# Four banks for attention scores and three for the products of the maxima, instead of three and four

### Which function is being tuned?

```python
# x: [1, 512, 512], ctx: [1, 8192, 512]; 16 heads, HEAD_DIM = 32
q, k, v = layernorm(x) @ Wq + bq, ctx @ Wk + bk, ctx @ Wv + bv   # split in heads
scores = einsum('bhqd,bhkd->bhqk', q, k) / sqrt(HEAD_DIM)
attn = softmax(scores, axis=-1)
x = x + einsum('bhqk,bhkd->bhqd', attn, v).reshape(B, S, D) @ Wo + bo
```

### What was edited?

The constants go from three score banks and four unit banks to four and three. The banks are numbered anew: scores rotate over banks 4 to 7, units over banks 0 to 2. As 64 is no multiple of three, a unit's bank now depends on its head too. The last head has no units beside it and keeps five banks for scores, and the bank of the denominators' sums is again the one that unit 36 of its head holds.

```diff
-BANKS, UNIT_BANKS = 3, 4
+BANKS, UNIT_BANKS = 4, 3
...
-        score = bank[4:7]
-        pass1 = [bank[7], bank[0], bank[1], bank[2]]
+        score = bank[4:8]
+        pass1 = bank[0:3]
         out_ps = bank[3]
-        last_score = score + pass1[0:2]
-        sum_bank, acc = pass1[2], bank[4:8]
+        last_score = score + pass1[0:1]
+        sum_bank, acc = pass1[1], bank[4:8]
...
+        def unit_bank(h, n):
+            return pass1[(UNITS * h + n) % UNIT_BANKS]
+
         def den_bank(h):
 
-            return pass1[UNIT_BANKS - 1] if h >= H - 2 else pass1[DEN_UNIT % UNIT_BANKS]
+            return pass1[UNIT_BANKS - 1] if h >= H - 2 else unit_bank(h + 2, DEN_UNIT)
...
-                pe.matmul(pass1[n % UNIT_BANKS][:, :], qs[0:KS, h % 3, t * P:(t + 1) * P],
+                pe.matmul(unit_bank(h, n)[:, :], qs[0:KS, h % 3, t * P:(t + 1) * P],
                           keys[0:KS, u, c * 512:(c + 1) * 512], start=True, stop=True).then_inc(p1_ready, 1)
...
-                dve.tensor_reduce(parts[:, n % C, n // C:n // C + 1], pass1[n % UNIT_BANKS][:, :], AX.X, ALU.max).then_inc(part_done, 1)
+                dve.tensor_reduce(parts[:, n % C, n // C:n // C + 1], unit_bank(h, n)[:, :], AX.X, ALU.max).then_inc(part_done, 1)
```

### Where does the old version spend its time?

How to read it: one execution, slowest core, us unless ns; L and a number is a source line. 1 busy time by engine, 2 the same in 40 slices (tenths; PEclk the granted TensorE clock), 3 DMA queues, 4 the chain that set the end, 5 groups by cost and what they waited for, 6 DMA issues and landing times.

```text
span 1383.4 us, 19809 instructions
## 1 busy us (share of the span) xinstructions
PE 1348.6 (97%) x7388; PEld 900.1 (65%) x7388; DVE 887.4 (64%) x1367; ACT 701.8 (51%) x1279; POOL 806.4 (58%) x260
## 2 busy tenths in 40 slices
PE   9999999999989999999999999999999997889999
PEld 7678888888855555555555655555555543668787
DVE  5333333434368878788787878878787813568572
ACT  4222222222246667677666767766676785342420
POOL 4000000000019999999999999999999994352341
PEclk9999999999999999999999999999999998999999
DMA  6586666666557988988898889889888765430130
GB/s 232 160 263 189 209 195 203 198 200 202 167 161 173 224 194 197 205 203 200 195 216 187 203 198 210 202 194 218 189 201 191 172 142 127 146 122 2 33 120 31
DMA packets 112064, 244.61 MB, mean 177 GB/s; under 512 B 18757, under 2 KB 51825, under 8 KB 96622
## 3 DMA queue, kind: packets, MB, share of 16 engines
q1 hardware_dynamic: 100750, 161.72, 39.2%
q0 software_dynamic: 11232, 81.79, 29.4%
HBM read 101.34 MB, written 53.63 MB: 112 GB/s over the span
## 4 chain that ended last, share of the span: by engine, by line
PE 62%; DVE 3%; DMA 2%; ACT 1%; SPq 1%; issue 1%; POOL 0%; DVEq 0%; POOLq 0%
PE bank L767 18%; PE bank L780 16%; PE bank L752 16%; PE bank L1368 7%; PE bank L803 1%; PE bank L807 1%; PE bank L852 1%; DVE parts L898 1%; DVE o_part L1557 1%; DMA qs<-low 1%; PE bank L1235 1%; DMA dma_sum<-denominators 1%; DVE rec L1580 0%; SPq L667 0%; ACT keys L1403 0%
## 5 line engine op out<-in xcount | busy, mean ns | idle before, releaser
L982 POOL TENSOR_TENSOR pool_sum<-prob,pool_sum 128x2048 f32<-128x2048 f32 x141 | 675.3, 4790 | 400.5 <-PE bank L780 391.6
L898 DVE TENSOR_REDUCE parts<-bank 128x1 f32<-128x512 f32 x952 | 580.4, 681 | 131.6 <-PE bank L752 130.2
L1018 ACT ACTIVATE prob<-bank 128x512 f32<-128x512 f32 x896 | 455.1, 614 | 159.1 <-PE bank L767 159.1
L767 PE MATMUL bank<-qs,keys 97*128 97x512 f32 x1024 | 414.8, 412 | 4.2 <-PEq L89 2.4
L752 PE MATMUL bank<-keys,qs 96*128 96x512 f32 x952 | 378.8, 398 | 0.0
L767 PEld LDWEIGHTS bank<-qs,keys 97*128 97x128 f32 x1024 | 193.0, 189 | 156.4 <-issue 93.2
L780 PE MATMUL bank<-prob,vh 128*32 128x512 f32 x1792 | 214.0, 602 | 0.7 <-ACT prob L1018 0.7
L752 PEld LDWEIGHTS bank<-keys,qs 96*128 96x128 f32 x952 | 181.2, 190 | 38.9 <-issue 5.7
L248 ACT ACTIVATE khi<-bank,bk_sb 128x512 fp32r<-128x512 f32 x64 | 43.8, 690 | 216.3 <-PE bank L400 214.0
L315 DVE SCALAR_TENSOR_TENSOR klo<-bank,bk_sb,khi 128x512 fp32r<-128x512 f32 x64 | 47.7, 750 | 116.6 <-ACT khi L248 116.6
L780 PEld LDWEIGHTS bank<-prob,vh 128*32 128x32 f32 x1792 | 48.6, 109 | 107.6 <-issue 82.0
(11 more groups left out here) (210 smaller groups left out, 1254.7 us busy)
## 6 DMA issues: line engine op xcount, KB each, us to landing
dma_sum<-prob POOLq DMA_DIRECT2D x78, 1024.0 KB, 9.5
keys<-keys_high SPq DMA_DIRECT2D x112, 256.0 KB, 4.7
keys_high<-khi SPq DMA_DIRECT2D x16, 1024.0 KB, 4.4
keys_low<-klo SPq DMA_DIRECT2D x16, 1024.0 KB, 7.8
values<-o_part SPq DMA_DIRECT2D x16, 1024.0 KB, 8.8
vh<-values SPq DMA_DIRECT2D x32, 512.0 KB, 7.4
o_part<-in_ctxT SPq DMA_DIRECT2D x15, 1024.0 KB, 10.8
keys<-keys_low SPq DMA_DIRECT2D x56, 256.0 KB, 4.5
```

What stands on the lines that cost most here:

```text
L767: pe.matmul(score_bank(h, k)[:, :], keys[0:KM, u, k * P:(k + 1) * P], qs[0:KM, h % 3, :], start=True, stop=True).then_inc(score_ready, 1)
L898: dve.tensor_reduce(parts[:, n % C, n // C:n // C + 1], pass1[n % UNIT_BANKS][:, :], AX.X, ALU.max).then_inc(part_done, 1)
L982: pool.tensor_tensor(total, four(h, q), total, ALU.add).then_inc(pool_added, 1)
L1018: act.activation(one(h, k), score_bank(h, k)[:, :], ACT.Exp, scale=1.0 / math.sqrt(HD)).then_inc(exp_done, 1)
```

### How fast was the old version?

| | |
|---|---|
| time, median of 3 | 1385.22 us (1383.62 to 1385.55) |
| profiled execution, its own time | 1385.13 us |
| its span | 1383.4 us |
| granted TensorE clock, mean | 0.987 |
| PE busy | 1348.6 us (97%) |
| DVE busy | 887.4 us (64%) |
| ACT busy | 701.8 us (51%) |
| POOL busy | 806.4 us (58%) |
| last chain, share of PE | 62% |
| L767, scores | x1024, 18% of the last chain |
| L752, units | x952, 16% |
| L780, values | x1792, 16% |

### What was expected?

TensorE was taken to bound the attention. Per head 3.0 + 0.65 + 0.2 + 0.5, about 4.3 us, over 14 heads about 60 us, plus one or two for the first head: 1446 us, 1425 to 1463 for 8 in 10.

### Did it help?

The edit cost 9.4% of the run time.

The changed kernel takes 1514.93 us (median of 4, 1513.27 to 1516.03) against 1385.1 us: a ratio of 1.0936, 95% interval 1.0923 to 1.0949. The forecast of 1446 us had the direction and missed the size: 130 us came, where 61 were forecast.

What follows compares the result with a forecast made beforehand.

Steps and rivals of the forecast that it cites:

- a fourth score bank buys nothing: TensorE's scores: their bank rotation never holds TensorE back, so one more score bank gains nothing.
- VectorE is too slow between bursts and that three banks no longer cover it: Nine-unit stretches between bursts: TensorE 0.47 us a unit, VectorE 0.61; ninth unit 0.5 us late, six times a head.
- The stretch of ten: One stretch of ten units in each head, claimed to pay about 0.65 us.
- the stretch with the head's final maximum pays 0.2 us more: One stretch a head also holds the reduction of the head's maxima: about 0.2 us more.
- the wait for the copy of the denominators adds 0.5 us: After the denominators' sums the borrowed bank returns one unit earlier; that unit waits for the copy, about 0.5 us a head.
- nothing outside these terms changes: Whole kernel: the terms alone make about 4.3 us a head, about 60 us over 14 heads.
- the first head gives one or two us more: First head, which has no early bursts: one or two us on top of the 14 heads' sum.
- The strongest way to the other side: Bank free well before the reduction's record ends, unit nine unhindered, spare score bank covers the rest: 1386 us; same 0.03, faster 0.02.

### Why the forecast had the direction and half the size

**The main cause of the measured 130 us.** Taking one of four unit banks away makes TensorE wait for VectorE before each burst (58 us of 120 over 14 heads), and the slower TensorE then meets GpSimd's 1 MB transfers at another phase: one of them is issued ahead of the last of four tiny transfers that the next head's scores need, by 0.7 us or more, in 11 of 15 heads. With only that large transfer held back until the tiny ones had landed, the kernel took 1445.8 us instead of 1514.9. So 69 us are the collision, and 61 us the rest.

**That a fourth score bank buys nothing: right.** TensorE's matmuls of scores had not waited for a bank before, and with three score banks beside the three unit banks the kernel took 1514.4 us, the same.

**That VectorE is too slow between bursts and that three banks no longer cover it: right.** The forecast put the ninth unit 0.5 us late in each stretch of nine, from TensorE's 0.47 us a unit against VectorE's 0.61, and the burst with it. The unit came 0.42 us late and the burst 0.52. The 0.61 was read a little high, as it divides by nine a stretch that ends with a whole record of 0.68; from start to start the reductions are 0.60 us apart. The stretch of ten paid 0.65 us, as was said. With reductions of half the columns, and so no lag, the kernel took 1388.7 us.

**That the stretch with the head's final maximum pays 0.2 us more: wrong, and small.** That reduction runs behind the one that gates the last unit of the stretch: burst follows first unit by 4.59 us there, as elsewhere (4.60).

**That the wait for the copy of the denominators adds 0.5 us: right.** It added 0.54 us in the head looked at; with it moved away, and the large transfer held back, the kernel took 7.75 us less, 0.55 us for each of 14 heads.

**That nothing outside these terms changes, so that 4.3 us a head over 14 heads give about 60 us: the step that failed.** Per head the terms hold: undisturbed heads went from 47.9 to 52.2 us, and with the collisions taken away the kernel took 61 us more than before. What failed is that the sum had no term for the four small transfers at a head's start. The forecast read that the scores waited 1.0 us in 300 us, in a row that names these transfers, and put that wait at nothing in the changed kernel. It measured 44.1 us there, in 11 of 15 heads, and the slow clock behind each wait came on top: 69 us in all. In the kernel before the transfers had at most 1 us to spare, and none in three heads. Nor did the forecast ask what moves when TensorE slows by 9% and GpSimd, 95% busy at its own 10.2 us a fold, does not. A fold came 4.4 to 5.7 us behind the first of the transfers, and a head longer by 4.3 us is of that order.

**That the first head gives one or two us more: a little low.** With the large transfer held back the first small ones went out 3.3 us later than in the kernel before.

A collision costs about 6 us: some 4 us of waiting, and 2 us because the granted clock fell to 1.2 GHz during the wait and stayed there for some 5 to 6 us of work. The Trainium skill, "TensorE: Matmul & The Clock Gate", section "Part 1: The HAM clock gate", has the idle array fall to the lower rate and activity release it; this trace agrees, 1.00 before the wait, 0.50 behind it. With the large transfer held back the mean clock was 0.988 again, against 0.963.

The strongest way to the other side that the forecast named, a bank free well before its reduction's record ends, did not happen: the last unit of the stretch started 0.06 us after the end that the reductions' records give (718.81 + 5 x 0.60 + 0.68 = 722.49, start 722.55).

### What carries over to other kernels?

Size a rotation of buffers by the consumer's lag at the end of the longest stretch without relief, not by its mean load: VectorE was idle for 55 of 300 us in the kernel before, and still gated once a bank was gone. Before taking slack from one engine, list the transfers that the slowed engine waits for already, however briefly, and the periodic large transfers of engines that will not slow with it; a changed pace moves one against the other. When a change costs about twice what its own waits explain, compare period by period: here four heads of 52.2 us among ten of 57 to 60 showed at once that two things were at work.

### What did the runs show of the hardware?

A small transfer does not suffer from a large one in general, but by its place against it. The trace counts the pieces (its packets) by queue: queue, kind: packets, MB, share of the time of 16 engines. GpSimd's folds, 128 pieces of 8 KB each, go by q0, the row transfers, in pieces of 4 bytes, by q1. In the changed kernel, for the head shown above, from 615.60 to 620.20 us and from there to 622.30; the fourth row transfer was issued at 614.81:

```profile
q0 software_dynamic: 126, 1.03, 120.9%
q1 hardware_dynamic: 18, 0.00, 0.5%
...
q1 hardware_dynamic: 192, 0.40, 69.3%
q0 software_dynamic: 16, 0.00, 0.3%
```

In the kernel before, from 677.00 to 681.90 us and from there to 684.20; the rows were issued from 680.66:

```profile
q0 software_dynamic: 124, 1.01, 99.2%
q1 hardware_dynamic: 28, 0.04, 4.3%
...
q1 hardware_dynamic: 575, 0.00, 14.2%
q0 software_dynamic: 19, 0.03, 7.8%
```

A row's pieces are due about 1.0 us behind its issue. In the kernel before the fold's data had nearly all moved by then, and the rows landed 1.9 to 3.4 us after their issue. With reductions of half the columns the fold's data ran on until 2.1 to 2.5 us behind the first row's issue in most heads, and the first row landed after 3.2 to 3.5 us, 1 us late. In the changed kernel the data of the fold that collides began to move about 1.5 us behind its issue, and while it moved next to nothing moved on the rows' queue. The first two rows had landed or were moving by then, after 1.9 to 3.1 us. The third, issued within 0.05 us of the fold, landed after 2.0 to 2.7 us in eight heads and after 8.0 us in three. The fourth, issued 0.7 to 1.6 us behind the fold, landed after 6.7 to 7.4 us, when the fold was over. The Trainium skill, "DMA: Bandwidth & Descriptors", section "Queues, rings and completion order", says that each DMA engine takes turns between its queues packet by packet, and drains a whole packet, typically some 9 to 17 descriptors, before it switches. A fold's 128 pieces are 8 to an engine if they are spread evenly over the 16, an estimate; so by that rule an engine's whole share could pass in one turn, and the 4.6 us of standstill on q1 agree with it. That this is the cause no run here tried; it stays open.

Of the clock: one wait of 3.8 us brought the granted clock from 1.00 to 0.50, while the last units of a stretch at 0.60 us from start to start instead of 0.47 left it at 1.00, in every head of the kernel with the fold held back.
